# A graph layer's node stage: the reciprocal root moves from GpSimd to VectorE

### Which function is being tuned?

```
h = silu(edge_scalars @ fc_w1 / sqrt(8));  weight = h @ fc_w2 / sqrt(64)        # per edge
f_s, f_v  = x through lin1;  sc_s, sc_v = x through sc                          # per node
edge_feat = products of f[src], the edge's attributes and weight                # per edge
mid  = segment_sum(edge_feat, dst) / sqrt(16)                                   # per node
conv = mid through lin2;  angle = 0.1 * (mid_s @ lin3_w) / sqrt(96) * node_attr
y    = x + cos(angle) * scfeat + sin(angle) * conv                              # per node
out  = (y - mean(y)) / sqrt(var(y) + 1e-5)                                      # over a node's 160 numbers
```

### What does the change do?

GpSimd's `root_of` and its places in the loop go. VectorE's `moments_of` grows from seven steps to seventeen: after the guess come ten links that compute the same root on VectorE. Products of two or three tiles are written as reductions with multiplication (`tensor_reduce` with `ALU.mult`) over tiles that lie side by side or are read twice (`twice`). The polynomial of the first refinement is written in another form: with h = v w^2, 0.375 h^2 - 1.25 h + 1.875 becomes a square plus 5/6. GpSimd keeps the two products, the angle's product, the scaling of sines and its part of the last normalisation. `mean_shift` now waits for VectorE's own `root_done`.

```
@@ -62,7 +62,6 @@
-    REFINE = 10
...
@@ -158,11 +157,10 @@
-        var = sb("var", [P, 2, NJ])
-        guess = sb("guess", [P, 2, NJ])
-        fix = sb("fix", [P, NJ])
-        fix2 = sb("fix2", [P, NJ])
-        root = sb("root", [P, NJ])
+        newton = sb("newton", [P, 2, 4, NJ])
+        centred = sb("centred", [P, BATCH, G + 1])
+        factors = sb("factors", [P, 2, 2, BATCH, G + 1])
+        factors2 = sb("factors2", [P, 2, BATCH, G + 1])
...
@@ -200,8 +198,8 @@
-        moments, guess_done, refined, mean_done, shift_done = (
-            sem(n) for n in ("moments", "guess_done", "refined", "mean_done", "shift_done"))
+        moments, root_done, mean_done, shift_done = (
+            sem(n) for n in ("moments", "root_done", "mean_done", "shift_done"))
...
-            def root_of(k):
-                pool.wait_ge(guess_done, k + 1)
-                if k >= STAGED:
-                    pool.wait_ge(norm_done, after(k - STAGED))
-                    pool.wait_ge(shift_done, k - STAGED + 1)
-                if k:
-                    pool.wait_ge(refined, at)
-                pool.tensor_tensor(out=t, in0=w, in1=w, op=ALU.mult).then_inc(refined, 1)
-                yield
-                pool.wait_ge(refined, at + 1)
-                pool.tensor_tensor(out=t, in0=t, in1=v, op=ALU.mult).then_inc(refined, 1)
-                yield
-                pool.wait_ge(refined, at + 2)
-                pool.tensor_scalar(u, t, 0.375, -1.25, ALU.mult, ALU.add).then_inc(refined, 1)
...
-                pool.wait_ge(refined, at + 9)
-                pool.tensor_tensor(out=rstd_mean[:, k % STAGED, 0, 0:n], in0=y, in1=u, op=ALU.mult).then_inc(refined, 1)
-                yield
...
@@ -408,30 +366,18 @@
-            behind = iter(())
             for g in range(NG):
                 b, i = LOAD_OF[g]
                 count = BATCHES[b][1]
-                for k in range(NK - 1):
-                    if g == after(k) + 2:
-                        behind = root_of(k)
                 if i == min(5, count - 1) and b >= 1 and b + 1 < NB:
                     scale_trig(b + 1)
                 if g + 1 < NG:
                     conv_times_sine(g + 1)
-                next(behind, None)
-                next(behind, None)
                 add_x(g)
                 if i == 2 and b + 1 < NB:
                     multiply_angle(b + 1)
-                next(behind, None)
-                next(behind, None)
-            for _ in behind:
-                pass
             for g in range(TAIL_FIRST, TAIL_MIDDLE):
                 normalize_tail(g)
-            for _ in root_of(NK - 1):
-                pass
...
@@ -771,12 +717,16 @@
-            ANGLE_LINKS, MOMENT_LINKS = 4, 5
+            ANGLE_LINKS, MOMENT_LINKS = 4, 15
...
+
+            def twice(t, count):
+
+                return t.rearrange("p i (j o) -> p i j o", o=1).to_broadcast([P, count, G, 2])
...
@@ -818,14 +768,56 @@
+                v, h = newton[:, k % 2, 0, 0:n], newton[:, k % 2, 2, 0:n]
+                guess, factor = factors[:, k % 2, 0, 0:count, 0:G], factors[:, k % 2, 1, 0:count, 0:G]
+                off = centred[:, 0:count, 0:G]
+                s375 = math.sqrt(0.375)
                 dve.wait_ge(moments, at + 4)
-                if k >= 2:
-                    dve.wait_ge(refined, (k - 1) * REFINE)
-                nc.vector.tensor_reduce(var[:, k % 2, 0:n], st[:, :, 2:9:3], X, ALU.add).then_inc(moments, 1)
+                nc.vector.tensor_reduce(v, st[:, :, 2:9:3], X, ALU.add).then_inc(moments, 1)
                 yield
                 dve.wait_ge(moments, at + 5)
-                nc.vector.tensor_scalar(guess[:, k % 2, 0:n].bitcast(i32), var[:, k % 2, 0:n].bitcast(i32),
-                                        -0.5, 1597463007.0, ALU.mult, ALU.add).then_inc(guess_done, 1)
+                nc.vector.tensor_scalar(guess.bitcast(i32), by_group(newton[:, k % 2, 0, :], count).bitcast(i32),
+                                        -0.5, 1597463007.0, ALU.mult, ALU.add).then_inc(moments, 1)
+                yield
+                dve.wait_ge(moments, at + 6)
+                nc.vector.tensor_reduce(by_group(newton[:, k % 2, 1, :], count), twice(guess, count), X, ALU.mult).then_inc(moments, 1)
+                yield
+                dve.wait_ge(moments, at + 7)
+                nc.vector.tensor_reduce(h, newton[:, k % 2, 0:2, 0:n].rearrange("p r n -> p n r"), X, ALU.mult).then_inc(moments, 1)
+                yield
+                dve.wait_ge(moments, at + 8)
+                nc.vector.tensor_scalar(off, by_group(newton[:, k % 2, 2, :], count), s375, -5.0 / 3.0 * s375,
+                                        ALU.mult, ALU.add).then_inc(moments, 1)
+                yield
+                dve.wait_ge(moments, at + 9)
+                nc.vector.tensor_reduce(by_group(newton[:, k % 2, 3, :], count), twice(off, count), X, ALU.mult).then_inc(moments, 1)
+                yield
+                dve.wait_ge(moments, at + 10)
+                nc.vector.tensor_scalar(factor, by_group(newton[:, k % 2, 3, :], count), 1.0, 5.0 / 6.0,
+                                        ALU.mult, ALU.add).then_inc(moments, 1)
+                yield
+                dve.wait_ge(moments, at + 11)
+                y, final = factors2[:, 0, 0:count, 0:G], factors2[:, 1, 0:count, 0:G]
+                c = math.sqrt(ROW)
+                nc.vector.tensor_reduce(y, factors[:, k % 2, :, 0:count, 0:G].rearrange("p r i j -> p i j r"),
+                                        X, ALU.mult).then_inc(moments, 1)
+                yield
+                dve.wait_ge(moments, at + 12)
+                nc.vector.tensor_reduce(by_group(newton[:, k % 2, 1, :], count), twice(y, count), X, ALU.mult).then_inc(moments, 1)
+                yield
+                dve.wait_ge(moments, at + 13)
+                nc.vector.tensor_reduce(h, newton[:, k % 2, 0:2, 0:n].rearrange("p r n -> p n r"), X, ALU.mult).then_inc(moments, 1)
+                yield
+                dve.wait_ge(moments, at + 14)
+                nc.vector.tensor_scalar(final, by_group(newton[:, k % 2, 2, :], count), -0.5 * c, 1.5 * c,
+                                        ALU.mult, ALU.add).then_inc(moments, 1)
+                yield
+                dve.wait_ge(moments, at + 15)
+                if k >= STAGED:
+                    dve.wait_ge(norm_done, after(k - STAGED))
+                    dve.wait_ge(shift_done, k - STAGED + 1)
+                nc.vector.tensor_reduce(by_group(rstd_mean[:, k % STAGED, 0, :], count), factors2[:, :, 0:count, 0:G].rearrange("p r i j -> p i j r"),
+                                        X, ALU.mult).then_inc(root_done, 1)
                 yield
...
             def mean_shift(k):
                 n = STATS[k][1] * G
-                dve.wait_ge(refined, (k + 1) * REFINE)
+                dve.wait_ge(root_done, k + 1)
```

More of the change, by code:

```diff
@@ L342, in scale_trig @@
                 last.then_inc(triga_done, 1)
-            def root_of(k):
-                n, at = STATS[k][1] * G, k * REFINE
-                v, w, t, u, y = var[:, k % 2, 0:n], guess[:, k % 2, 0:n], fix[:, 0:n], fix2[:, 0:n], root[:, 0:n]
-                c = math.sqrt(ROW)
-                pool.wait_ge(guess_done, k + 1)
-                if k >= STAGED:
-                    pool.wait_ge(norm_done, after(k - STAGED))
-                    pool.wait_ge(shift_done, k - STAGED + 1)
-                if k:
-                    pool.wait_ge(refined, at)
-                pool.tensor_tensor(out=t, in0=w, in1=w, op=ALU.mult).then_inc(refined, 1)
-                yield
-                pool.wait_ge(refined, at + 1)
-                pool.tensor_tensor(out=t, in0=t, in1=v, op=ALU.mult).then_inc(refined, 1)
-                yield
-                pool.wait_ge(refined, at + 2)
-                pool.tensor_scalar(u, t, 0.375, -1.25, ALU.mult, ALU.add).then_inc(refined, 1)
-                yield
[L362 to L367, removed]
-                pool.wait_ge(refined, at + 5)
-                pool.tensor_tensor(out=y, in0=w, in1=u, op=ALU.mult).then_inc(refined, 1)
-                yield
-                pool.wait_ge(refined, at + 6)
-                pool.tensor_tensor(out=t, in0=y, in1=y, op=ALU.mult).then_inc(refined, 1)
-                yield
-                pool.wait_ge(refined, at + 7)
-                pool.tensor_tensor(out=t, in0=t, in1=v, op=ALU.mult).then_inc(refined, 1)
-                yield
-                pool.wait_ge(refined, at + 8)
-                pool.tensor_scalar(u, t, -0.5 * c, 1.5 * c, ALU.mult, ALU.add).then_inc(refined, 1)
-                yield
-                pool.wait_ge(refined, at + 9)
-                pool.tensor_tensor(out=rstd_mean[:, k % STAGED, 0, 0:n], in0=y, in1=u, op=ALU.mult).then_inc(refined, 1)
-                yield
             def conv_times_sine(g):
```

### What does the profiler show before the change?

How to read it: one execution, slowest core, us unless ns; L and a number is a source line. 1 busy time by engine, 2 the same in 40 slices (tenths; PEclk the granted TensorE clock), 3 DMA queues, 4 the chain that set the end, 5 groups by cost and what they waited for, 6 DMA issues and landing times. The chain is left out here.

```text
span 1675.1 us, 29301 instructions
## 1 busy us (share of the span) xinstructions
PE 1307.0 (78%) x8524; PEld 1149.1 (69%) x8524; DVE 1034.6 (62%) x4934; ACT 815.2 (49%) x1880; POOL 1352.0 (81%) x1189
## 2 busy tenths in 40 slices
PE   6999999999977768677777777677777187877773
PEld 5888888888866657666766666566666166666662
DVE  5888888888864554454455444554545067777776
ACT  3666666666643334333333333333333027777775
POOL 7777878787888888888888787888887488999985
PEclk9999999999997988888788887988888689999997
DMA  9993444445444444444444454444445668888854
GB/s 372 381 354 104 79 76 79 77 83 88 77 67 78 66 63 75 71 63 63 78 64 64 64 79 62 67 78 63 65 64 114 193 258 314 330 319 326 323 217 157
DMA packets 114764, 235.21 MB, mean 140 GB/s; under 512 B 17264, under 2 KB 77232, under 8 KB 111024
## 3 DMA queue, kind: packets, MB, share of 16 engines
q0 software_dynamic: 75264, 64.68, 28.8%
q1 hardware_dynamic: 28080, 137.15, 21.2%
q10 hardware_dynamic: 11264, 31.52, 5.8%
HBM read 135.88 MB, written 97.40 MB: 139 GB/s over the span
## 5 line engine op out<-in xcount | busy, mean ns | idle before, releaser
L304 POOL DMA_INDIRECT acc<-shared,row_sb x392 | 636.6, 1624 | 145.9 <-issue 98.4
L742 DVE TENSOR_TENSOR shared<-shared 128x192 f32<-128x192 f32 x196 | 70.4, 359 | 488.8 <-ACT shared L607 488.6
L506 PE MATMUL XTZ<-constants_sb,x_shared 128*128 128x128 f32 x588 | 120.1, 318 | 226.8 <-DMA x_shared<-x_odd,src_sb 226.6
L291 POOL DMA_INDIRECT x_shared<-xa,src_sb x196 | 214.5, 1094 | 60.2 <-issue 45.1
L291 POOL DMA_INDIRECT x_shared<-x_odd,src_sb x196 | 207.4, 1058 | 59.7 <-issue 45.4
L506 PEld LDWEIGHTS XTZ<-constants_sb,x_shared 128*128 128x128 f32 x588 | 67.3, 153 | 257.1 <-DMA x_shared<-x_odd,src_sb 244.6
L466 PE MATMUL OC<-constants_sb,shared 128*128 128x193 f32 x784 | 233.5, 385 | 0.0
L615 ACT COPY shared<-XTZ 128x384 f32<-128x384 f32 x196 | 93.7, 478 | 285.3 <-PE XTZ L506 285.1
L449 PE MATMUL OC<-shared 128*128 128x161 f32 x784 | 201.0, 342 | 2.5 <-ACT shared L579 2.1
L453 PE MATMUL OC<-shared 128*128 128x161 f32 x782 | 192.3, 331 | 0.0
L579 ACT ACTIVATE shared<-OC,is_last 128x161 f32<-128x161 f32 x392 | 155.0, 395 | 75.6 <-PE OC L453 41.4
(11 more groups left out here) (92 smaller groups left out, 2855.2 us busy)
## 6 DMA issues: line engine op xcount, KB each, us to landing
acc<-xnt_zeros SPq DMA_DIRECT2D x50, 644.0 KB
out<-shared SPq DMA_DIRECT2D x98, 320.0 KB, 9.0
x_shared<-xa SPq DMA_DIRECT2D x13, 2254.0 KB, 8.9
shared<-acc SPq DMA_DIRECT2D x13, 2254.0 KB, 15.4
dstrow_sb<-dst_rows ACTq DMA_DIRECT2D x49, 576.0 KB, 4.2
acc<-shared,row_sb POOLq DMA_INDIRECT x392
x_shared<-x_last SPq DMA_DIRECT2D x13, 448.0 KB, 9.4
x_shared<-xa,src_sb POOLq DMA_INDIRECT x196, 2.9
```

What stands on the lines that cost most here:

```text
L291: pool.indirect_dma_start(out=x_sb[:, slot, j * ROWA:(j + 1) * ROWA], out_offset=None, in_=(xa, x_odd)[j], in_offset=bass.IndirectOffsetOn ...
L304: pool.indirect_dma_start(out=acc, out_offset=bass.IndirectOffsetOnAxis(ap=row_sb[:, t:t + 1], axis=0), in_=comb_sb[:, k % RING, j, :], in ...
L506: last = nc.tensor.transpose(XT[:, b * P:(b + 1) * P], x_sb[:, a % X_RING, column:column + P], ident_sb[:, :])
```

### How long did it take before?

| | |
|---|---|
| Time, median of 3 runs | 1676.55 us |
| The profiled execution: time, span | 1676.98 us, 1675.1 us |
| Busy over the span: PE, DVE, ACT, POOL | 1307.0, 1034.6, 815.2, 1352.0 us |
| Node stage, first y to the end | 1343.5 to 1675.1 us |
| Mean granted TensorE clock | 0.903 of full |

### What was predicted before the run?

GpSimd, busy 20.39 of 22.5 us per batch and idle 1.45 for `guess`, was taken as the bound. Twelve batches saving 24.5 us plus 1.4 at the end make 25.9: 1676.98 - 25.9 = 1651.1, predicted 1651, range 1643 to 1664.

### What happened to the run time?

New time over old: 0.984, so faster.

The changed kernel took 1647.7 us (median of four runs, 1646.31 to 1656.88) against 1676.89 beside it; the ratio is 0.984, its 95% interval [0.981, 0.987]. 1651 was forecast. It is long in the edge stage alone, which the change does not touch: its first y is at 1354.05 us, against 1343.48 before. So the comparison goes by the node stage, from the first y to the end: 331.6 us before (1343.48 to 1675.1), 301.1 after (1354.05 to 1655.1), 30.6 less. A second profile of the same kernel, among the experiments, has its first y at 1346.92.

A forecast was written before the change was run, and what follows sets the result against it.

The forecast's parts named there:

- the circle: Node stage: cross-engine loop through angles, sines and `scale_trig` sets the batch at 20.44 us against 22.48; places number groups 0 to 6.
- the price of a link: VectorE's root steps between y and stats: 0.16 us per reduction, 0.08 per scalar step; bounds 0.08 and 0.29.
- `scale_trig` to y of place 5: From GpSimd's scaling of sines to VectorE's y of the batch's group 5: 3.05 us.
- y of place 5 to place 1: From y of group 5 to y of the next batch's group 1, at GpSimd's pace: 7.47 us.
- Places 1 and 2: Groups 1 and 2 of a batch, now at VectorE's pace with eight links each: 3.21 + 3.13 = 6.34 us.
- y of place 3 to the end of `red`: VectorE at group 3 of a batch: 2.80 us, and 0.08 for the mean.
- `red` to `scale_trig`: From VectorE's `red` through ScalarE's sines to GpSimd's scaling: 0.70 us.
- The end: Last whole root to first tail normalisation: 21.4 us instead of 22.86, 1.4 less; afterwards fourteen last stores set the length.
- Rival A: VectorE, places 1 to 3: links don't overlap, 0.29 us each, batch 23.13 us; slower, 1689 us; chance 0.07.
- Rival B: DMA engines become the bound: at a 0.90 share a batch takes 21.48 us, 1664 us in all; chance 0.12.
- Rival C: Angles don't hold GpSimd: batch is GpSimd's own 18.1 us, 54 us saved, 1623 us; chance 0.03.
- D: GpSimd not relieved, because its products wait for something else in the same place: about 1676 us; chance 0.04.

The follow-up runs named there:

- place 6: Changed kernel with GpSimd scaling the sines at the batch's group 6 instead of 5 (groups count from 0): 1631.1 us, 0.974 of the kernel before.
- the reordered tail: Changed kernel with VectorE's seven tail normalisations of groups 84 to 90 put ahead of the last seventeen links: 1643.2 us, 0.981 of the kernel before.
- the loads parted: Kernel with both edits, plus three stores between a batch's load of x and load of acc: 1625.2 us, 0.970 of the kernel before.
- the root one place later: Kernel before, root still on GpSimd but one group later, shift and normalisation too: 1659.0 us, 0.990 of the kernel before.
- loads parted from the sixth batch: Kernel with both edits, plus three stores between a batch's two loads only from the sixth batch on: 1620.5 us, 0.966 of the kernel before.
- both edits: Changed kernel with sines scaled at group 6 and seven tail normalisations ahead of the last links: 1628.3 us, 0.971 of the kernel before.

### Why was the prediction right?

The node stage became 30.6 us shorter where 25.9 was forecast; the circle was right, the price of a link too high. That the time lies nearer (29.2 less) is chance, since the edge stage varies by more than the difference: first y stood between 1339 and 1354 us in the twelve profiles. The prediction's 0.2% as what a measurement can tell was too fine for the same reason: single runs of the kernel before took 1670.4 to 1685.5 us.

*The circle.* Every term can be read in the rows after. `scale_trig` to y of place 5: 1468.48 to 1471.53, 3.05, as forecast. y of place 5 to place 1: 1451.41 to 1458.89, 7.48 (7.47). Places 1 and 2: 3.09 + 2.93 = 6.02, where 6.34 was forecast. y of place 3 to the end of `red`: 1464.91 to 1467.79, 2.88 (2.88). `red` to `scale_trig`: 0.69 (0.70). The sum is 20.12 against 20.44, and the whole difference lies in the price of links. That the wait ahead of `scale_trig` takes over was forecast at 2.3 us and is 1.96; place 6 in the experiment shows that it was this wait that held the batch, not only that it stands there. One reading behind the 0.70 was off: GpSimd had not come free 0.03 us ahead of `scale_trig` (1469.70), and the start was not the sines' alone. Before the change:

```profile
1468.41 1.32 POOL L398 TENSOR_TENSOR shared<-shared,x_shared 128x640 f32<-128x640 f32 x1
1469.29 0.32 ACT L636 ACTIVATE trig<-redabs,half_pi 128x28 f32<-128x28 f32 x1
```

The product ended at 1469.73 and the sines at 1469.61, so the two came out within 0.12 us of each other; that the 0.70 could stand for the way through the sines alone (0.69 after) was luck.

*The price of a link* was the mis-sized term. 0.16 was taken for every reduction, from links that fold strided statistics (1459.42 to 1459.82 in the earlier trace rows). Those still cost that (1460.58 to 1460.98: 0.40 against 0.23). The new ones, which fold two neighbours or two rows, cost 0.12: stats 0.35 apart (1461.29 to 1461.64), y 0.41 (1462.36 to 1462.77). Scalar steps cost 0.08 to 0.09. The row that would have shown it was in the trace before, the square of `mdiff` between two y 0.41 apart, and was not used:

```profile
1458.63 0.38 DVE L854 SCALAR_TENSOR_TENSOR shared<-W,trig_a,shared 128x160 f32<-128x160 f32 x1
1458.92 0.21 DVE L814 TENSOR_REDUCE mdiff<-mdiff 128x28 f32<-128x56 f32 x1
1459.04 0.38 DVE L854 SCALAR_TENSOR_TENSOR shared<-W,trig_a,shared 128x160 f32<-128x160 f32 x1
```

Eight such reductions at 0.04 less make the 0.32 us. Over twelve batches that is 3.8 of the 4.7 us by which the node stage's gain (30.6) exceeded the sum (25.9); the rest is the end, 20.58 instead of 21.4, nearly all of it on the links of the last two roots between y and stats.

*The end.* That the last stores set it, and that VectorE's vanished wait pays nothing, came out (14.69 and 14.65 us), and the reordered tail shows it.

*Rival A* (links that overlap nothing) is refuted by the rows after. The reduction at 1461.53 starts 0.08 us before the stats of 1461.29 has ended, and the next stats starts 0.09 before that reduction's end. The Trainium skill's "VectorE: DVE Perf Modes", section "The DRAIN you can't avoid", has the next instruction wait for an empty pipe; these rows disagree with it as a rule for every instruction. The prediction left out that the section's first paragraph adds an exception, "A next op that is not held starts earlier", so the page does not make rival A the forecast; the rows show such earlier starts. The advice to save instructions stands elsewhere on that page, among its "Rules for kernel authors". Alone and each waiting for the last, links start 0.21 apart in the rows of the tail before; between other work they cost little more than half of that.

*Rival B* (DMA) did not bind at 20.1 us, at 361 GB/s and a share of 0.96. As the next bound it was half right: at place 6 stores did become what VectorE waits for. That it is a bound on bytes alone was wrong: with the loads parted the same bytes fit into 18.2 us. *Rival C* needed the wait moved, which the change does not do; with the wait at place 6 and the loads parted the batch is C's (18.22 us). *D* is refuted by the rows after, where the products follow one another, and by the root one place later, which relieves GpSimd of the wait alone and gains 1.46 us per batch.

Where GpSimd's relief went: of the 4.3 us per batch by which its own pace (18.2) lies under 22.48, the change brought 2.36, and 1.9 turned into the wait ahead of `scale_trig`.

### What carries over to other kernels?

When work is taken off the fullest engine, follow the next cross-engine loop (here angle, sine, scale) around in rows and sum it: that sum, not the engine's relief, was the new batch here. Moving one wait a place later in the queue then won another 1.08 us per batch, and 1.90 once the stores' order was no longer in the way. Before moving work, look whether the engine was slowed by the work or by waiting for its input; a place later in the same queue took three changed lines and won 1.46 us, where the whole change won 2.36. A DMA share of 1.00 is no proof of a bound on bytes: change the order with the bytes kept before believing it.

### What was not expected of the hardware?

Over stretches of 19 or 20 us the DMA engines showed a share of 0.99 to 1.01 at 381 to 391 GB/s in one order of issue (place 6), and 1.00 to 1.02 at 383 to 419 in another (loads parted from the sixth batch), with the same transfers per batch; the means are 387 and 404. The ranges overlap, and with both edits and the loads not parted single stretches reach 398 at 1.01; so the length of the batches, 19.1 and 18.2 us for the same bytes, is the better measure. In these runs, then, the share did not tell a full engine from a queue in which the needed transfer stands behind others. Whether the stores merely stand behind the loads, or the engines also move a burst of loads more slowly, was not tried and stays open. The Trainium skill's "DMA: Bandwidth & Descriptors", section "Where 436 GB/s comes from", puts the limit between HBM and SBUF at about 358 GB/s per core and the ceiling of the SBUF ports at 435; the first is there one core's half of a stack's 716. The 405 and 409 held over 19 us here, with one core running, lie above the first and below the second; so that half did not bind here, and the measurement decides.
